# Unread bf16 products put into TensorE's waits at two places of a two-layer gated attention kernel

**Profile.** The page is one execution under the profiler, slowest core; times in us unless marked ns, Lnnn a source line. Parts: engine busy times, 40 slices in busy tenths (PEclk is TensorE's granted clock), DMA queues, the critical chain, the costliest instruction groups (busy, mean ns, idle before and its releaser), DMA issues. The chain is left out here.

```text
span 1308.0 us, 30735 instructions
## 1 busy us (share of the span) xinstructions
PE 1151.0 (88%) x9967; PEld 695.7 (53%) x9967; DVE 1128.9 (86%) x1976; ACT 941.6 (72%) x1526; POOL 894.8 (68%) x798
## 2 busy tenths in 40 slices
PE   3999999808999999999999999999999999639954
PEld 2888888601555555555555555555555555424532
DVE  3588888889999999999999999999999999273346
ACT  1244444343999999999999999999999999521213
POOL 2054454662899999999999898999888888610100
PEclk8899999956999999999999999999999999868976
DMA  2355655545666666766767776776767655595900
GB/s 89 127 195 191 210 184 207 139 126 172 136 138 115 137 144 119 142 141 123 138 140 126 135 144 132 125 145 132 131 140 133 119 106 113 111 290 157 277 3 14
DMA packets 418864, 184.63 MB, mean 141 GB/s; under 512 B 376275, under 2 KB 405995, under 8 KB 418776
## 3 DMA queue, kind: packets, MB, share of 16 engines
q1 hardware_dynamic: 395736, 152.82, 54.0%
q10 hardware_dynamic: 19584, 18.44, 4.3%
q0 software_dynamic: 3456, 12.29, 3.8%
HBM read 63.04 MB, written 32.35 MB: 73 GB/s over the span
## 5 line engine op out<-in xcount | busy, mean ns | idle before, releaser
L894 ACT ACTIVATE probs<-x_ps,nbias,sq_tile 128x1000 uint8<-128x1000 f32 x672 | 785.8, 1198 | 25.3 <-PE x_ps L826 14.8
L914 DVE TENSOR_REDUCE mx<-m_ps 128x500 f32 (+1 forms) x1344 | 799.0, 668 | 5.0 <-PE m_ps L818 4.7
L798 POOL CAST probsT<-words 125x1024 bf16<-125x1024 uint8 x672 | 673.6, 1041 | 92.3 <-PE o_ps L838 53.5
L818 PE MATMUL m_ps<-keys,q_stat 128*128 128x500 bf16 x1344 | 488.2, 381 | 32.4 <-PEq L643 23.3
L826 PE MATMUL x_ps<-keys,q_stat 128*128 128x500 bf16 x1344 | 399.4, 379 | 18.4 <-ACT probs L894 12.2
L838 PEld LDWEIGHTS o_ps<-v_int,probsT 125*128 125x128 bf16 x5376 | 294.2, 96 | 198.5 <-POOL probsT L798 4.9
L838 PE MATMUL o_ps<-v_int,probsT 125*128 125x32 bf16 x5376 | 321.2, 177 | 4.6 <-POOL probsT L798 4.6
L818 PEld LDWEIGHTS m_ps<-keys,q_stat 128*128 (+1 forms) x1344 | 130.1, 97 | 178.4 <-DVE mx L914 89.7
L421 PE MATMUL kv_ps<-wkv,v_int 128*125 128x256 f32 x768 | 182.6, 381 | 0.0
L421 PEld LDWEIGHTS kv_ps<-wkv,v_int 128*125 128x125 f32 x768 | 136.0, 189 | 23.4 <-issue 0.4
L894 ACT ACTIVATION_READ_ACCUMULATOR probs<-x_ps,nbias,sq_tile (+1 forms) x672 | 144.4, 215 | 0.0
(11 more groups left out here) (219 smaller groups left out, 790.3 us busy)
## 6 DMA issues: line engine op xcount, KB each, us to landing
kT_split<-v_int ACTq DMA_DIRECT2D x72, 250.0 KB, 3.2
keys<-kT_split SPq DMA_DIRECT2D x240, 75.0 KB, 2.6
v_int<-in_ctx SPq DMA_DIRECT2D x24, 500.0 KB
ctxT<-v_int SPq DMA_DIRECT2D x24, 500.0 KB, 4.3
v_int<-ctxT SPq DMA_DIRECT2D x4, 1500.0 KB, 8.0
keys<-ctxT SPq DMA_DIRECT2D x4, 1500.0 KB, 15.2
v_int<-in_ctx POOLq DMA_DIRECT2D x12, 500.0 KB, 13.1
words<-probs SPq DMA_TRANSPOSE x336, 3.3
```

The costliest lines, as they stand in the source:

```text
L798: m = nc.gpsimd.tensor_copy(probsT[0:KT, u % RING, r, :, :], pairs[:, :, :, r])
L818: pe.matmul(m_ps[:, k % MB, 0:CH], q_flat[:, bass.ds(n * 128, 128)], keys[pair % 2][:, k * CH:(k + 1) * CH], start=True, stop=True).then_i ...
L894: nc.scalar.activation(probs[:, at:at + len(ks) * CH // BLK, 0:BLK].rearrange("p (a b) c -> p a b c", a=len(ks)), x_ps[:, k % XB:k % XB + ...
L914: nc.vector.tensor_reduce(mx[:, bass.ds(in_pair(n, pair), 1), k], m_ps[:, k % MB, 0:CH], AX_X, ALU.max).then_inc(max_ready, 1)
```

**Timings so far.**

| | before |
|---|---|
| time, median of 3 (range) | 1308.41 us (1307.46 to 1308.86) |
| the profiled execution: time, span | 1309.71 us, 1308.0 us |
| TensorE (PE) busy over the span | 1151.0 us (88%) |
| VectorE (DVE) busy | 1128.9 us (86%) |
| ScalarE (ACT) busy | 941.6 us (72%) |
| mean granted TensorE clock, whole span | 0.941 |
| stretch 1160 to 1170 us: PE, DVE busy; granted clock | 1.67, 9.10 us; 0.50 |
| stretch 1190 to 1240 us: granted clock | 1.00 |
| stretch 1260 to 1270 us: PE, DVE busy; granted clock | 1.11, 8.18 us; 0.63 |
| stretch 1290 to 1300 us: PE, DVE busy; granted clock | 3.12, 9.00 us; 0.67 |

**Task.**

```python
x = x + jnp.tanh(g_xattn[0]) * _L0_xattn_ref(_layernorm(x), ctx_2048, ...)   # 16 heads, int8-like q, k, v, weights
x = x + jnp.tanh(g_ffn[0]) * _L0_ffn_ref(_layernorm(x), L0_ffn_kernel, L0_ffn_bias)
x = x + jnp.tanh(g_xattn[1]) * _L1_xattn_ref(_layernorm(x), ..., ctx_2048, ctx_2048, L1_xattn_wq, ...)
x = x + jnp.tanh(g_ffn[1]) * _L1_ffn_ref(_layernorm(x), L1_ffn_w_gating, L1_ffn_w_linear)

def _L0_ffn_ref(x, kernel, bias):
    y = jnp.einsum('bsd,df->bsf', fake_quant(x), fake_quant(kernel)) + fake_quant(bias)
    return fake_quant(jax.nn.relu(y))

def _L1_ffn_ref(x, w_gating, w_linear):            # _qdot: fp8 inputs, bf16 result; hidden size 1024
    gate_value = jax.nn.gelu(_qdot(x, w_gating[0]))
    return _qdot(gate_value * _qdot(x, w_gating[1]), w_linear)
```

**Modification.**

`keep_clock(n)` puts n products of a 128 x 128 identity with 512 columns of bf16 weights into TensorE's queue. Each writes all of PSUM bank 7, and none is read. They stand ahead of the turns of the first layer's feed-forward input (8 and 12), of the second layer's input (14 and 18, and 3 behind it), of the second feed-forward's input (10 and 10, and 3 behind it), and ahead of the wait for the first hidden slice (8): 86 products in all. The wait for `wT_copied` moves up, because bank 7 is one of those which ACT copies from.

```diff
--- before.py
+++ after.py
@@ -1338,8 +1338,15 @@
                             m = pe.matmul(rows_of(banks[2:4])[j], srcT[:, h, j * RT:(j + 1) * RT], w[:, h, :], start=(h == 0), stop=(h == 1))
                     m.then_inc(prod_ready, 1)
 
+                def keep_clock(products):
+
+                    for _ in range(products):
+                        pe.matmul(banks[7][:, :], identb[:, :], w8[:, 0:512], start=True, stop=True)
+
                 def turn_and_multiply(n, src, srcT, w):
                     for r in range(2):
+                        if n == 2:
+                            keep_clock(8 + 4 * r)
                         turn_rows(n, src, r)
                         pe.wait_ge(turned4_copied, 2 * (n - 1) + r + 1)
                         rows_times(srcT, w, r)
@@ -1370,11 +1377,13 @@
 
                 pe.wait_ge(fb_loaded, 48)
                 turn_and_multiply(1, att, aT, wp)
+                pe.wait_ge(wT_copied, 4)
                 turn_and_multiply(2, rb, rbT, k_int)
                 for r in range(2):
+                    keep_clock(14 + 4 * r)
                     turn_rows(3, xs, r)
+                keep_clock(3)
                 pe.wait_ge(turned4_copied, 6)
-                pe.wait_ge(wT_copied, 4)
                 for k in range(2):
                     for e in range(2):
                         for h in range(2):
@@ -1463,7 +1472,9 @@
                 for r in range(2):
                     rows_times(aT, wT[:, 3, :, :], r)
                 for r in range(2):
+                    keep_clock(10)
                     turn_rows(4, rb, r)
+                keep_clock(3)
                 pe.wait_ge(turned4_copied, 8)
 
                 def project(i):
@@ -1483,6 +1494,8 @@
                 for i in range(HS // 2):
                     if i < HS // 2 - 1:
                         project(i + 1)
+                    if i == 0:
+                        keep_clock(8)
                     pe.wait_ge(act_rdy, i + 1)
                     for j in range(NRT):
                         for s in (2 * i, 2 * i + 1):
```

**Forecast.** TensorE mostly waits for VectorE, so its pace counts only where its work ends others' waits: two places, bound 6.5 us. About 2.2 us of the first and 1.5 us of the second, 3.7 us in all, gave 1304.7 us, range 1301.9 to 1307.8.

**Effect.** Run time stayed within half a per cent, down by 0.18%.

| | before | after |
|---|---|---|
| time, median of 20 runs each | 1307.28 us (1303.43 to 1309.84) | 1304.51 us (1300.79 to 1308.23) |
| ratio after to before | | 0.9982, 95% interval 0.9973 to 0.9990 |
| the profiled execution: time, span | 1309.71, 1308.0 us | 1306.52, 1304.8 us |
| PE busy over the span | 1151.0 us | 1168.5 us |
| DVE, ACT busy | 1128.9, 941.6 us | 1128.7, 941.8 us |

The kernel is faster by 0.18%, which is 2.4 us by the ratio (1.3 to 3.5 us by its interval; 2.8 us between the medians). Other engines do the same work, and TensorE does 17.5 us more.

What follows compares the result with a forecast made beforehand.

Steps and rivals of the forecast that it cites:

- the first term: Turn of the last half and query and key products behind it: a held clock gains about 2.2 us.
- the second of its two terms: Second feed-forward, first projection and wait for slice three: a held clock gains about 1.5 us.
- First step: Second layer's query and key products and turn before them: about 2.2 us taken of 3.2 us at a held clock.
- The bound: Turn and query and key products: a full clock from the start gives back 2.7 + 0.5 = 3.2 us.
- the attention hands the gain on: Attention behind the query and key products: it is TensorE's own, so the first place's gain reaches the end.
- Second step: Gaps before turns: 2 to 3 us idle stays, so the clock falls in some and rises sooner than before.
- Third step: Second feed-forward: about 1.5 us taken of 3.3 us, from the first projection (1.3 us) and slice three (some 2 us).
- the bound itself: Second feed-forward: a held clock at the first projection and third slice gives back 3.3 us together.
- The way in which it could have been slower: Half-clock batches delay turns and projection by 0.6 to 1.7 us each; time about 1310 us; chance of slower 0.05.

**Why the prediction was right, and where one of its terms was not.**

**Outcome.** 1304.7 us was forecast and 1304.51 us measured; the gain was taken as 3.7 us and is 2.4 us by the ratio of the runs (0.9982, interval 0.9973 to 0.9990). The direction and the mechanism of the first term held; the second of its two terms was much too large. That the times agree to 0.2 us is luck: the forecast went down from 1308.41 us, the median of three runs, where 20 runs of the kernel before give 1307.28 us, and this offset of 1.1 us hid most of the 1.3 us by which the gain was taken too high.

**The main cause.** TensorE's clock is back at full sooner while it makes the second layer's queries and keys, which the whole second attention waits for. Those 16 products took 9.03 us before and 7.21 us after: at half clock for their first 5.5 us before, and for 2.1 us after. With the unread products at this place alone the kernel took 1304.76 us (ratio 0.9983), all of the gain. With the same number of products at the same places, but 8 columns wide in place of 512, the granted clock was 0.51 from 1155 to 1182 us, the 16 products took 9.12 us, and the kernel was no faster (0.9996, 0.9986 to 1.0006). So it is the time for which the products keep TensorE busy, and not their order or the moved wait.

**First step: the query and key products give back 2.2 us of at most 3.2 us.** Right in kind, and a little high. In the profiled executions the stretch from the last turn to the attention fell from 12.03 to 10.32 us, 1.71 us. It was 10.32 us as well with the products at this place alone, and 12.12 us with the products at the second feed-forward alone and with 8 columns. The bound held: batches that filled the gaps kept the clock at 1.00 there, and the stretch fell by 3.15 us. That the attention hands the gain on held too: the wait for the last context rows ended 56.00 us after the attention's start before, and 56.29 us after it with the change.

**Second step: batches shorter than the gaps leave 2 to 3 us of idle, so the clock falls in some and rises sooner.** Right in kind. The idle rests were 1.75, 1.94, 0.79 and 2.46 us in the first chain, the first three below what was expected (the 0.79 us because its batch ran at half clock for 2.2 of its 4.26 us), and 2.68 and 2.36 us at the second feed-forward; the clock fell near 1164 us and was back by 1168 us, and fell again near 1177.6 us and was back at 1181 us, where before it stayed at half from 1157 to 1184 us. The Trainium skill's page TensorE: Matmul & The Clock Gate tells in its section "HAM oscillation — how this bites in real kernels" of a kernel that waits between bursts of products and starts each burst at the low clock. The trace agrees: before the change 4.67 and 5.95 us of waiting stand ahead of two turns at 0.50, and batches that filled the waits kept it at 1.00.

**Third step: the second feed-forward gives 1.5 us of at most 3.3 us.** This one missed; the term measured 0.3 us at most (33.92 to 33.60 us from the last turn to the end), and no product is needed for that: with none at this place the stretch was 33.60 us as well, and with the products at this place alone it was 34.20 us and the kernel took 1306.99 us (ratio 0.9997, 0.9988 to 1.0007). Three things were overlooked. First, at the head, the three products behind the turn ran at half clock and took 1.49 us, so that the projection began 1.57 us after the turn and not 1.19 us; that ate the 0.3 us by which it was shorter. Second, ahead of the third slice, the clock fell again at about 1280 us, just when the products of that chain began, and they were as slow as before (2.95 us against 2.91 us). Third, the bound itself was too high. It looked at the waits of before only, and took the fourth slice's for settled. Where the clock was held up to the third slice, TensorE finished early, idled 2.26 us, and made the fourth slice's projection at half clock in 2.93 us and not 1.67 us. A wait of 1.7 us came up that had been none. So even filled gaps gave 1.85 us here and not 3.3 us: 1.46 us at the head (1.3 us was taken) and 2.07 us at the third slice (2 us was taken), less 1.68 us given back at the fourth.

**The way in which it could have been slower.** Batches at half clock would hold up the turns. Some did in part (14 products in 4.26 us, where 18 at full took 4.05 us), but 0.79 us of the gap was left even so, and no turn came late. Only the sets of three behind a turn held anything up, by about 0.4 us at each place: the query and key products began 1.07 us after the turn's end and the projection as long after its own, where ScalarE's copy alone accounts for 0.63 us.

**What the two profiled executions say beyond that.** Their spans differ by 3.2 us, more than the 2.4 us of the runs. Of that, 1.4 us lies in the attention, where nothing was changed. Before, the clock fell behind a 1.71 us wait for context rows, and what followed took 9.22 us and not 7.52 us; after, it stayed up behind a wait of 2.00 us. With the products at the second feed-forward alone it stayed up as well, and with products of 8 columns it fell. How often it falls there over many executions was not measured, and whether the change shifts these odds stays open.

**What to carry to other kernels.**

When an engine's clock drops in the waits of a chain, what that costs is what the next long piece of its work on the critical path loses, and it can be read off as half of the time from that piece's start to the rise of the granted clock (here half of 5.5 us, and the piece took 9.03 us in place of 6.28 us). Filler must fill the gap: partly filled gaps gave 0.18% here and filled ones 0.46%. Filler at half clock takes twice as long, so check that a batch which fills the gap starts at full clock: 26 products took 5.78 us of a gap of about 6.5 us here, and by the same count they would take an estimated 11.6 us at half clock. In a loop of slices, a faster early slice can make the engine idle longer before a later one, so count the waits that will arise there and not only those that the profile before shows.

**What the runs showed of the hardware.**

- The same kind of wait does or does not bring the clock down: a 1.71 us and a 2.22 us wait for context rows were followed by a fall, waits of 1.56, 2.00 and 2.62 us at the same point of three other kernels were not. The Trainium skill's page TensorE: Matmul & The Clock Gate says of the clock's rise, in the section "Part 1: The HAM clock gate (the "warmup" mystery)", that it comes at varying points from run to run because the chip's watch is not tied to the kernel's start; no run here shows whether that is behind these falls. A stage's time in one execution is then uncertain by the price of a fall, here 1.7 us, which is as large as the effect.
- Apart from the 0.4 us by which each set of three behind a turn held up what followed, unread products of 512 columns cost nothing that can be seen: DVE's and ACT's busy times are within 0.2 us, and 17.5 us of added TensorE time made the kernel faster.
- At the second feed-forward's head, ScalarE's table load takes 1.28 us with the granted clock at 1.00 (batches that fill the gaps) and at 0.50 (products at the second feed-forward alone), and DVE waits through it. The Trainium skill's page ScalarE: Activation LUTs, section "What ACT_TABLE_LOAD costs", states about 1283 ns for the load, which the trace bears out, and about 1380 ns of drain beside it, which it doesn't: after the change the copy ahead of it ends at 1272.38 us, the load starts at 1272.40 us and the gelu at 1273.69 us.
